# ScalarE's copies ahead of its normalisation in the head of a transformer block, with eight row buffers

## The edit

In the head, ScalarE's normalisation of a tile is issued after the copies of the pair before (`ln1_se` behind the calls of `ln1_turn`); the normalised rows rotate over eight buffers, the four of before and the four tiles P that later hold the exponentials; for the first two tiles the power is taken of each by itself; and a one-column Identity on ScalarE is issued at the start, behind GpSimd's first memset, so that the function table is loaded there. Nothing behind the head is edited.

```diff
--- before.py
+++ after.py
@@ -178,7 +178,9 @@
             return d_w[n][p % 2].inc(GP.dma_start(wsl[n][p % 2][:], wqkv_d[n, p]))
 
         w_in = {(1, 0): load_slice(1, 0)}
-        GP.memset(mhalf[:], -0.5)
+        half_in = s_gp.inc(GP.memset(mhalf[:], -0.5))
+        need(SE, half_in)
+        s_se.inc(SE.activation(nm2[:, 0:1], mhalf[:, 0:1], AF.Identity))
         GP.memset(sixteenth[:], -1.0 / 16.0)
         GP.memset(onesb[:], 1.0)
         for i in range(2):
@@ -548,40 +550,59 @@
         t1_mm = {}
         xn_in = {}
 
+        xn1 = [xn[i] if i < NXN else P[i - NXN] for i in range(2 * NXN)]
+
+        def ln1_stats(t):
+            need(VE, x_in[t])
+            st = st6[t % 4]
+            for h in range(2):
+                m = s_ve.inc(VE.bn_stats(st[:, 6 * h:6 * (h + 1)], x_tile[t][:, 512 * h:512 * (h + 1)]))
+            need(VE, m)
+            return s_ve.inc(VE.bn_aggr(mv[:, 2 * t:2 * t + 2], st[:]))
+
+        def ln1_power(t, n, m):
+
+            var = mv[:, 2 * t:2 * (t + n)].rearrange("p (t c) -> p t c", c=2)[:, :, 1]
+            need(VE, m)
+            m = s_ve.inc(VE.tensor_scalar(ve[:, t:t + n], var, EPS, None, ALU.add))
+            need(GP, m, gp_ones)
+            m = s_gp.inc(GP.tensor_tensor(rs[:, t:t + n], ve[:, t:t + n], mhalf[:, 0:n], ALU.pow))
+            need(GP, m)
+
+        nm_in = {}
+
+        def ln1_gp(t):
+            nm_in[t] = m = s_gp.inc(GP.tensor_scalar(nm[:, t:t + 1], mv[:, 2 * t:2 * t + 1], rs[:, t:t + 1],
+                                                     -1.0, ALU.mult, ALU.mult))
+            if t % 4 != 0:
+                need(GP, m, t1_mm.get(t - 2 * NXN))
+                xn_in[t] = s_gp.inc(GP.tensor_scalar(xn1[t % (2 * NXN)][:], x_tile[t], rs[:, t:t + 1],
+                                                     nm[:, t:t + 1], ALU.mult, ALU.add))
+
+        def ln1_se(t):
+            need(SE, nm_in[t], t1_mm.get(t - 2 * NXN))
+            xn_in[t] = s_se.inc(SE.activation(xn1[t % (2 * NXN)][:], x_tile[t], AF.Identity,
+                                              bias=nm[:, t:t + 1], scale=rs[:, t:t + 1]))
+
         def ln1_pair(j):
 
-            for t in (2 * j, 2 * j + 1):
-                need(VE, x_in[t])
-                st = st6[t % 4]
-                for h in range(2):
-                    m = s_ve.inc(VE.bn_stats(st[:, 6 * h:6 * (h + 1)], x_tile[t][:, 512 * h:512 * (h + 1)]))
-                need(VE, m)
-                m = s_ve.inc(VE.bn_aggr(mv[:, 2 * t:2 * t + 2], st[:]))
-            two = slice(2 * j, 2 * j + 2)
-            var = mv[:, 4 * j:4 * j + 4].rearrange("p (t c) -> p t c", c=2)[:, :, 1]
-            need(VE, m)
-            m = s_ve.inc(VE.tensor_scalar(ve[:, two], var, EPS, None, ALU.add))
-            need(GP, m, gp_ones)
-            m = s_gp.inc(GP.tensor_tensor(rs[:, two], ve[:, two], mhalf[:], ALU.pow))
-            need(GP, m)
-            for t in (2 * j, 2 * j + 1):
-                m = s_gp.inc(GP.tensor_scalar(nm[:, t:t + 1], mv[:, 2 * t:2 * t + 1], rs[:, t:t + 1], -1.0,
-                                              ALU.mult, ALU.mult))
-                if t % 4 == 0:
-                    need(SE, m, t1_mm.get(t - NXN))
-                    xn_in[t] = s_se.inc(SE.activation(xn[t % NXN][:], x_tile[t], AF.Identity,
-                                                      bias=nm[:, t:t + 1], scale=rs[:, t:t + 1]))
-                else:
-                    need(GP, m, t1_mm.get(t - NXN))
-                    xn_in[t] = s_gp.inc(GP.tensor_scalar(xn[t % NXN][:], x_tile[t], rs[:, t:t + 1],
-                                                         nm[:, t:t + 1], ALU.mult, ALU.add))
+            if j == 0:
+                ln1_power(0, 1, ln1_stats(0))
+                ln1_gp(0)
+                ln1_power(1, 1, ln1_stats(1))
+                ln1_gp(1)
+                return
+            ln1_stats(2 * j)
+            ln1_power(2 * j, 2, ln1_stats(2 * j + 1))
+            ln1_gp(2 * j)
+            ln1_gp(2 * j + 1)
 
         def ln1_turn(t, eng, sem):
             b = next_bank()
             need(TE, xn_in[t], const_in)
             for k in range(NK):
-                ins = TE.transpose(bank_b[b][:, 128 * k:128 * (k + 1)], xn[t % NXN][:, 128 * k:128 * (k + 1)],
-                                   identb[:])
+                ins = TE.transpose(bank_b[b][:, 128 * k:128 * (k + 1)],
+                                   xn1[t % (2 * NXN)][:, 128 * k:128 * (k + 1)], identb[:])
             t1_mm[t] = s_te.inc(ins)
             need(eng, t1_mm[t])
             dst = S_k[:, :, 128 * t:128 * (t + 1)]
@@ -611,6 +632,8 @@
                 ln1_turn(2 * j - 2, SE, s_se)
                 last = (VE, s_ve) if 2 * j == NT else (SE, s_se)
                 ln1_turn(2 * j - 1, *last)
+            if j < NT // 2 and j % 2 == 0:
+                ln1_se(2 * j)
             if g >= 0 and j < NT // 2:
                 if j % 2 == 0:
                     held = {1: first_proj(1, g), 0: first_proj(0, g)}
```

## What the kernel has to compute

```python
def attn(x, Wq, Wk, Wv, Wp):            # 16 heads of 64, x: 8 x 2048 x 1024 f32
    q, k, v = x @ Wq, x @ Wk, x @ Wv    # each reshaped to (B, N, 16, 64)
    scores = einsum('bnhk,bmhk->bhnm', q, k) / 8
    out = einsum('bhnm,bmhv->bnhv', softmax(scores), v).reshape(B, N, D)
    return x + out @ Wp
def ffn(x, W1, W2, W3, bias):
    return tanh(x @ W1 @ W2 @ W3 + bias)
x = x + attn(layernorm(x), ...)
x = x + ffn(layernorm(x), ...)          # layernorm: (x - mean) / sqrt(var + 1e-5)
```

## Where the time went without the edit

| | |
|---|---|
| time before, median of 3 runs | 739.94 us (738.05 to 740.62) |
| time of the profiled execution | 738.59 us |
| its span (slowest core, core 4) | 736.9 us |
| spans of the 8 cores | 728.9 to 736.9 us |
| mean granted TensorE clock of the cores | 0.994 to 0.999 |
| busy share of the span: TensorE / ScalarE / VectorE / GpSimd | 91% / 81% / 36% / 17% |
| first exponential (line 380) starts | 67.40 us |
| projections of group 1 on the chain that ended last (from 37.13) | 3.40 us, 15 matmuls |
| projections of group 2 on it (from 47.36) | 6.15 us, 15 matmuls |
| first weight slice of the values, issued | 19.68 us |
| share of the 16 DMA engines busy, 10 to 30 us | 0.97 to 1.04 |

### One profiled run, no edit

One profiled execution on the slowest core, in us unless ns is written; L12 is line 12 of the kernel. 1 busy time (PEld: TensorE's weight loads), 2 busy tenths in 40 slices (PEclk: granted clock), 3 DMA queues, 4 the chain that ended last, 5 costly groups with the idle time before them and its releaser, 6 DMA issues.

```text
span 736.9 us, 21842 instructions; the slowest of 8 cores (728.9 to 736.9 us)
## 1 busy us (share of the span) xinstructions
PE 667.8 (91%) x9003; PEld 433.2 (59%) x9112; DVE 264.9 (36%) x589; ACT 599.0 (81%) x599; POOL 124.8 (17%) x168
## 2 busy tenths in 40 slices
PE   1689899999999999999999999999998889999996
PEld 0356576666666766676667656665566455544443
DVE  4804322233223322332332233224322342566663
ACT  2545899999899999999999989999998999444443
POOL 5760000000000002000000000012010112366654
PEclk9989999999999999999999999999999999999999
DMA  8859600011010003810101000032034000244332
GB/s 242 263 83 162 115 17 2 11 22 16 4 16 2 3 2 50 124 17 2 16 16 17 8 10 2 3 107 67 2 57 62 1 2 2 94 137 151 135 115 115
DMA packets 13344, 41.87 MB, mean 57 GB/s; under 512 B 1600, under 2 KB 1728, under 8 KB 13248
## 3 DMA queue, kind: packets, MB, share of 16 engines
q0 software_dynamic: 5904, 15.21, 13.6%
q1 hardware_dynamic: 7056, 25.17, 10.3%
q10 hardware_dynamic: 288, 0.10, 0.1%
HBM read 46.76 MB, written 8.39 MB: 75 GB/s over the span
## 4 chain that ended last, share of the span: by engine, by line
PE 84%; issue 6%; ACT 4%; DVE 3%; DMA 2%; SPq 0%; POOL 0%; DVEq 0%; ACTq 0%; POOLq 0%
PE sc L368 18%; PE pv L396 16%; PE fl L215 13%; PE fl L254 8%; PE sc L519 5%; PE sc L462 4%; PE fl L341 4%; PE fl L324 4%; PE fl L462 3%; ACT P L380 3%; PE sc L215 3%; DMA aoT<-x 2%; PE fl L420 2%; PE pv L519 1%; ACT S L589 1%
## 5 line engine op out<-in xcount | busy, mean ns | idle before, releaser
L380 ACT ACTIVATE P<-sc,cb 128x1024 bf16<-128x1024 f32 x512 | 528.3, 1114 | 39.0 <-PE sc L368 27.3
L396 PEld LDWEIGHTS pv<-v,P 128*128 128x128 bf16 x4096 | 157.7, 97 | 48.8 <-issue 22.2
L396 PE MATMUL pv<-v,P 128*128 128x65 bf16 x4096 | 173.7, 193 | 9.5 <-issue 4.3
L368 PE MATMUL sc<-qT,kT 64*128 64x256 bf16 x2048 | 157.5, 272 | 2.7 <-ACT P L380 1.8
L368 PEld LDWEIGHTS sc<-qT,kT 64*128 64x128 bf16 x2048 | 78.6, 94 | 42.7 <-issue 25.2
L530 ACT ACTIVATE S<-S 128x512 f32<-128x512 f32 x32 | 20.1, 629 | 58.4 <-DVE S L526 58.4
L254 PE MATMUL fl<-wv,S 128*128 128x128 bf16 x960 | 63.6, 219 | 1.5 <-DVE g L304 0.3
L254 PEld LDWEIGHTS fl<-wv,S 128*128 128x128 bf16 x960 | 54.1, 98 | 12.1 <-issue 11.9
L215 PE MATMUL fl<-S,wq 128*128 128x512 bf16 x196 | 51.5, 379 | 5.0 <-issue 4.5
L215 PE MATMUL fl<-S,wk 128*128 128x512 bf16 x183 | 48.0, 380 | 5.5 <-issue 4.7
L266 DVE CAST v<-fl 128x512 bf16<-128x512 f32 x29 | 20.1, 692 | 80.0 <-PE fl L254 76.4
(11 more groups left out here) (119 smaller groups left out, 555.7 us busy)
## 6 DMA issues: line engine op xcount, KB each, us to landing
xs<-x SPq DMA_DIRECT2D x22, 512.0 KB, 5.4
out<-S SPq DMA_DIRECT2D x15, 512.0 KB, 2.9
aoT<-x SPq DMA_DIRECT2D x8, 512.0 KB, 11.4
wk<-wqkv POOLq DMA_DIRECT2D x8, 256.0 KB, 8.5
wq<-wqkv POOLq DMA_DIRECT2D x8, 256.0 KB, 4.9
wv<-wqkv POOLq DMA_DIRECT2D x8, 256.0 KB, 4.6
bufA<-w1t POOLq DMA_DIRECT2D x4, 512.0 KB, 11.5
bufB<-w POOLq DMA_DIRECT2D x4, 512.0 KB, 22.1
```

Of the source, the lines that this page charges most:

```text
L368: ins = TE.matmul(sc[s][:, 512 * h + QC * i:512 * h + QC * (i + 1)], kT[p % 2][64 * h:64 * (h + 1), 128 * m:128 * (m + 1)], qT[p % 2][64 * ...
L380: exp_in[t] = s_se.inc(SE.activation(P[t % NPB][:], sc[s][:], AF.Exp, bias=cb[p % 2][:], scale=0.125))
L396: ins = TE.matmul(bank[PV0][:, col:col + 65], P[t % NPB][:, off:off + 128], v[p % 2][:, VW * (2 * m + h):VW * (2 * m + h) + 65], start=(u ...
```

## Expected

Up to the first exponential, a chain alternating between engines (normalised rows, transposes, copies, projections) was taken to bind. About 5.4 us from the schedule plus up to 2.7 from the clock, 5.4 to 8.1, gave 733.0 us (729.5 to 736.5).

## Measured

New time over old: 0.9879, so faster.

| | before | after |
|---|---|---|
| median time | 739.56 us (738.05 to 740.62) | 730.29 us |
| ratio | | 0.9879, 95% interval 0.9853 to 0.9905 |
| profiled execution, slowest span | 738.59, 736.9 us (core 4) | 729.96, 728.2 us (core 6) |
| spans of the eight cores | 728.9 to 736.9 us | 725.1 to 728.2 us |
| first exponential, mean of the cores | 66.3 us (63.91 to 69.25) | 61.3 us (60.12 to 62.09) |

The change takes 9.3 us off the median, 1.2%. The mean of the eight spans falls by 6.3 us, from 733.1 to 726.8; the slowest falls by 8.7, because the cores now lie closer together. Of these 8.7 us between core 4 before and core 6 after, 5.9 lie ahead of the first exponential (67.40 against 61.52 us) and 2.8 behind it.

The account below looks back on a forecast made before the run.

Parts of the forecast that it names:

- the first turn: Ahead of the first projection: with copies before ScalarE's normalisation it starts near 22.1 instead of 24.76 us, a gain of 2.6 us.
- the schedule's terms: In the head, copies ahead of normalisation start the projections sooner in three turns, together about 5.4 us.
- The head's gain: What is gained before the first exponential, at 67.4 us, should reach the end one for one; later steps are untouched.
- the later two: Later two turns of the head: normalisation's 1.24 us leaves the path between transposes and copies; projections start 1.3 to 1.5 us sooner each.
- that risk: In the head, the values' weights, issued at 19.68 among saturated transfers, may land late and lessen the sum; no size given.
- The step on the clock: TensorE's 3.26 us wait before the projections at 47.36, then half pace: a 2 us gap may spare up to 2.7 us.
- A reason in the forecast: In the later two turns GpSimd's tiles are ready, because eight buffers end its 2.70 us wait for transposes.
- the early table load and the split power: At the head's start: they only help the first two tiles, tile 3's data and statistics come later; given nothing.
- The rival forecast: Head: weights and GpSimd's chain hold TensorE, slow clock moves and eats about 4 us; 738.5 us; within 0.3% had chance 0.10.

## Looking back

### Why the prediction was right, and where its sum was not

**The main cause is the order of ScalarE's instructions.** In the kernel before, ScalarE's normalisation of the tile that comes later (1.24 us) was issued ahead of copies whose transposes were done, so TensorE waited 3.87, 3.10 and 3.26 us (on the slowest core) ahead of the first three groups of projections. In the first turn ScalarE even stood idle until 21.57 us, when that later tile's statistics came, though the transposes to be copied were done at 19.3 and 20.9 us. With the new order TensorE waits 1.25, 1.76 and 1.76 us. With that order alone changed the kernel took 729.16 us, a ratio of 0.9895 (0.9873 to 0.9917); with everything but the order changed it took 737.20 us, 1.0000 (0.9985 to 1.0015); the whole change, timed again on a second chip, came to 0.9882 (0.9857 to 0.9908) of the kernel before there. The Trainium skill, "PSUM — Partial Sum Buffer", section "Engine vs sequencer instructions", says that ScalarE's queue is strictly first in, first out. The trace agrees: a copy whose transposes were done started 1.14 us late, behind the normalisation that had been issued ahead of it.

**The forecast of the time was right in its range and short at its centre.** It gave 733.0 us (729.5 to 736.5) and faster with a chance of 0.88; measured were 730.3 us. That it stayed inside, 0.8 us from the lower end, is in part luck, for the sum behind it reached 8.1 us at most and 9.3 were measured: the schedule's terms were 1.6 us too large, and what the sum had too small or not at all (the clock on more cores than one, cores that lie closer together, a shorter rest of the program) was more than that. The head's gain did reach the end: the first exponential came 5.0 us earlier as a mean over the cores, and the rest of the program was 1.3 us shorter as a mean. Between the slowest cores of the two profiles the rest differs by 2.8 us (669.5 against 666.7); the forecast had no term for that, and as the cores of one profile differ by 2.7 to 4.5 us there, chance has a part in it.

**The sum of the schedule, 5.4 us, was too large.** It was built of 2.6 us in the first turn and 1.3 to 1.5 us in each of the later two. The first turn gave 2.4 us. The third gave 1.1 us, because it is the time between two starts on ScalarE (1.14 us) that is saved, not the whole length of 1.24 us and more. The second gave the same 1.1 us behind the first projection of the values, but that projection now came so early that on five of eight cores it waited 0.5 to 1.5 us for its weights, and 0.3 us was left as a mean. The forecast had named that risk and put no number to it. With those weights issued right behind the queries' slice the wait was gone on all cores, and the first exponential stood at 60.1 us against 61.3 and 60.8 in the two profiles of the changed kernel (0.3 to 0.5 us of that lead was there before this turn began); the kernel's time did not show it (0.9885 against 0.9882). So the schedule gave 3.8 us, not 5.4.

**The step on the clock was right in kind and too narrow in scope.** The forecast took one slow stretch, on the slowest core, and up to 2.7 us for it. In fact five of the eight cores ran a stretch ahead of the first exponential at half clock (1.2 GHz for 2.4), and none in the changed kernel; behind the third group's start alone it cost core 4 2.5 us and core 5 2.9 us. The mean of such losses over the cores is 1.2 us. The clock's part was isolated by filling TensorE's two later waits in the kernel before with spare matmuls: the schedule stayed, no core fell to half clock ahead of the first exponential, and the kernel took 735.00 us against 737.4. So the clock is worth 2.4 us of the 8.2 that the order alone gave on that chip, and the rest is the schedule with the shorter rest of the program. As the time is that of the slowest core, the losses weigh more than their mean: filling the waits took 1.1 us off the mean span of the cores and 2.5 off the slowest. The reverse shows it as well: two spare activations ahead of the copies in the changed kernel brought waits of 2.9 to 3.3 us back, half clock on seven of eight cores, and 4.1 us (733.27 against 729.16); the one core that kept its clock lost 2.0 us of schedule. The Trainium skill, "TensorE: Matmul & The Clock Gate", "Part 1: The HAM clock gate", says that idleness puts TensorE at half clock and activity gives it back; these two runs agree with the direction.

**A reason in the forecast was true and not needed.** It said that GpSimd's tiles would be ready because eight buffers spare it its wait of 2.70 us for transposes. Eight buffers do take that wait away, with the old order too, where nothing was gained by it (737.20 us, 1.0000). With four buffers and the new order the tiles were ready as well: most of the wait went with the late copies, and the up to 1.31 us that some cores kept did not delay the projections. That the early table load and the split power give nothing held.

**The rival forecast, 738.5 us with the slow clock moved elsewhere, fell.** No stretch of slow clock appeared ahead of the first exponential in any of the three kernels that have the new order and nothing put in its way (the order alone, the whole change, the change with early weights).

**What stays open.** From the first exponential to the end the cores took 666.6 to 666.8 us as a mean in the three kernels with the old order, and 665.3 to 665.8 us in four profiles with the new one (665.9 in the one with spare activations). This 1 us, about a tenth of the gain, is seen and not explained. The difference between the whole change and the order alone, 0.9882 and 0.9895, is inside the intervals.

### What to carry to other kernels

Where an engine with an in-order queue both feeds the next stage (copies out of PSUM) and works ahead (normalises a later tile), issue the feeding work first; look in the timeline for an instruction that starts just ahead of a copy whose producer ended before. A wait of TensorE should be priced twice, once as itself and once for the clock that may fall in it, on every core and not only on the slowest, since which cores lose it differed from profile to profile. Before adding buffers for an engine that waits for them, ask whether anything waits for that engine in turn: here buffers took the wait away and gave nothing, and the order alone, which left up to 1.31 us of it, gave the whole gain.
